# A recommendation tower: the last chunk's one-hot lookups in steps 4 to 7, and a new order in the head and the early steps

## The diff under test

Chunk 3's one-hot columns are made in steps 4 to 6 and looked up in steps 5 to 7; chunk 2's are made in steps 1 to 3. Chunk 3's lookups write to columns 128 to 463 of `top_ps`, beside the second layer's sums in columns 0 to 127, without the start flag. The first `z2` waits for chunk 2's hot copy alone, and `top1` for chunk 3's. ScalarE copies h1 of steps 1 to 3 ahead of the second part, and spreads the rows before the sums' third copy; TensorE places the rows before `layer_lo`. In step 0 the lookups stand behind the placing of block 1, and six `keep_warm` matmuls stand in step 1. In the head, the loads of W0 go to the queue of SyncE behind the spread of the first hot rows, and the work on W0 stands behind the one-hot columns of chunk 0. VectorE's helper functions and `keep_warm` also move up in the file, unchanged; that is left out below.

```diff
-MADE = {0: [(1, 4), (1, 5), (1, 6)], 1: [(2, 0), (2, 1), (2, 2), (2, 3), (2, 4)],
-        2: [(2, 5), (2, 6), (3, 0), (3, 1), (3, 2)], 3: [(3, 3), (3, 4), (3, 5), (3, 6)]}
+MADE = {0: [(1, 4), (1, 5), (1, 6)], 1: [(2, 0), (2, 1)], 2: [(2, 2), (2, 3), (2, 4)], 3: [(2, 5), (2, 6)],
+        4: [(3, 0), (3, 1)], 5: [(3, 2), (3, 3), (3, 4)], 6: [(3, 5), (3, 6)]}
+LOOKED_UP = {0: MADE[0], 2: MADE[1], 3: MADE[2], 4: MADE[3], 5: MADE[4], 6: MADE[5], 7: MADE[6]}
+TAKEN_OUT = {0: 1, 4: 2, 7: 3}
 
 DENSE_STEP = CHUNK_BLOCKS + 2
-LOOKED_UP = {0: MADE[0], 2: MADE[1], 3: MADE[2][:2], 4: MADE[2][2:] + MADE[3]}
-TAKEN_OUT = {0: 1, 3: 2, 4: 3}
 IN_HEAD = [(1, 0), (1, 1), (1, 2), (1, 3)]
...
-        hot_ps = top_ps[:, 0:HOT_COLS].rearrange("p (s u d) -> p s u d", s=PARTS, u=HOT)
+        def hot_ps(c):
+            first = CHUNK if c == CHUNKS - 1 else 0
+            return top_ps[:, first:first + HOT_COLS].rearrange("p (s u d) -> p s u d", s=PARTS, u=HOT)
...
-            sp.dma_start(id_rest_sb[:], id_rest).then_inc(rest_ids_loaded, DMAS_IN)
             sp.wait_ge(rows_saved, DMAS_IN)
             rows_on_all = rows_dram.rearrange("u b -> (u b)")[None, :].broadcast_to([P, HOT * BATCH]) \
                 .rearrange("p (u b) -> p u b", u=HOT)
             sp.dma_start(hot_all[:, :, 0:CHUNK], rows_on_all[:, :, 0:CHUNK]) \
                 .then_inc(first_rows_spread, DMAS_IN)
+            sp.dma_start(w0_ab_sb[:], w0_ab).then_inc(w0_loaded, DMAS_IN)
+            sp.dma_start(w0_ba_sb[:], w0_ba).then_inc(w0_loaded, DMAS_IN)
             sp.dma_start(hot_all[:, :, CHUNK:], rows_on_all[:, :, CHUNK:]) \
                 .then_inc(rest_rows_spread, DMAS_IN)
+            sp.dma_start(id_rest_sb[:], id_rest).then_inc(rest_ids_loaded, DMAS_IN)
+            sp.dma_start(ident_sb[:], ident).then_inc(ident_loaded, DMAS_IN)
             sp.dma_start(wtop1_dense_sb[:], wtop1_dense).then_inc(dense_loaded, DMAS_IN)
             sp.dma_start(dense_sb[:], dense).then_inc(dense_loaded, DMAS_IN)
...
             for u in range(HOT):
                 one_hot_columns(0, u)
+            dve.wait_ge(w0_loaded, 2 * DMAS_IN)
+            nc.vector.tensor_tensor(w0_ab_sb[:], w0_ab_sb[:], w0_ba_sb[:], ALU.add) \
+                .then_inc(w0_step, 1)
+            split(0, 0, True)
             dve.wait_ge(w0_step, 2)
             nc.vector.tensor_tensor(w0_lo[:], w0_ab_sb[:], w0_hi[:].bitcast(F32), ALU.subtract) \
                 .then_inc(w0_step, 1)
@@ -398,91 +490,6 @@
             nc.vector.scalar_tensor_tensor(w0_hi[:, TILES, :], w0_hi[:, TILES, :].bitcast(F32),
                                            masks_sb[:, PER_TILE + 1:PER_TILE + 2], w0_ab_sb[:, TILES, :], ALU.mult, ALU.add) \
                 .then_inc(w0_step, 1)
...
                     take_lo(n + 1, 0, False)
                 if more > 1:
                     take_rest(n + 2, k + 2, False)
+                made = MADE.get(n, ())
+                for c, u in made[:1]:
+                    one_hot_columns(c, u)
                 if more and n + 1 >= SPREAD_BY_ACT:
                     spread_rows(n + 1, k + 1)
                 if more > 1:
                     take_third(n + 2, k + 2)
                     stack_parts(n + 2, k + 2, False)
-                for c, u in MADE.get(n, ()):
+                for c, u in made[1:]:
                     one_hot_columns(c, u)
 
 
-            split(0, 0, True)
...
                     keep_top1(c, 1)
                 if more:
                     take_hi(n + 1, 0, False, [0])
+                early = n + 1 < SPREAD_BY_ACT
+                if early:
+                    spread_rows(n + 1, k + 1)
+                if n in TAKEN_OUT and c is None:
+                    keep_hot(TAKEN_OUT[n])
                 keep_sums(n - 1, k - 1, sums_c, [2])
                 if more:
                     take_hi(n + 1, 0, False, [1])
@@ -704,29 +718,27 @@
                     keep_top2(c)
                 if c is not None and k % CHUNK_BLOCKS == 3:
                     keep_z2(c)
+                    if n in TAKEN_OUT:
+                        keep_hot(TAKEN_OUT[n])
                 keep_sums(n - 1, k - 1, sums_c, [3])
+                if early:
+                    keep_h1(n, False)
                 if more > 1:
                     take_second(n + 2, k + 2)
-                if more and n + 1 < SPREAD_BY_ACT:
-                    spread_rows(n + 1, k + 1)
-                keep_h1(n, False)
-                if n in TAKEN_OUT:
-                    keep_hot(TAKEN_OUT[n])
+                if not early:
+                    keep_h1(n, False)
                 if mlp:
                     keep_y(c)
 
             def keep_hot(c):
 
                 act.wait_ge(one_hot_used, HOT * (c + 1))
-                copy(hot_sb[c][:], hot_ps).then_inc(hot_ready, 1)
+                copy(hot_sb[c][:], hot_ps(c)).then_inc(hot_ready, 1)
...
-            act.dma_start(w0_ab_sb[:], w0_ab).then_inc(w0_loaded, DMAS_IN)
-            act.dma_start(w0_ba_sb[:], w0_ba).then_inc(w0_loaded, DMAS_IN)
-            act.dma_start(ident_sb[:], ident).then_inc(ident_loaded, DMAS_IN)
...
             copy(hot_parts[:, :, 1, :], hot_left[:]).then_inc(hot_split, 1)
-            act.wait_ge(w0_step, 1)
-            copy(w0_hi[:], w0_ab_sb[:]).then_inc(w0_step, 1)
 
             act.wait_ge(one_hot_used, HOT)
             act.wait_ge(zeroed, 1 + 2 * CHUNK_BLOCKS)
             for s in range(PARTS):
-                copy(parts[0][32 * s:32 * s + 32, FREE:FREE + HOT, :], hot_ps[0:32, s]).then_inc(first_placed, 1)
+                copy(parts[0][32 * s:32 * s + 32, FREE:FREE + HOT, :], hot_ps(0)[0:32, s]).then_inc(first_placed, 1)
             take_first(0, 0, 0, True)
             keep_hot(0)
             take_second(0, 0)
+            act.wait_ge(w0_step, 1)
+            copy(w0_hi[:], w0_ab_sb[:]).then_inc(w0_step, 1)
             keep_middle(0, 0, True)
             keep_outer(0, 0, 0, True)
             keep_outer(0, 0, 1, True)
...
                 t = c * HOT + u
                 pe.wait_ge(one_hot_ready, t + 1)
                 for k in range(hot_tiles[u]):
-                    last = nc.tensor.matmul(hot_ps[:, :, u, :], one_hot[t % RING][:, k, :],
+                    last = nc.tensor.matmul(hot_ps(c)[:, :, u, :], one_hot[t % RING][:, k, :],
                                             hot_parts[:, hot_first_tile[u] + k],
-                                            start=(k == 0), stop=(k == hot_tiles[u] - 1))
+                                            start=(k == 0 and c < CHUNKS - 1),
+                                            stop=(k == hot_tiles[u] - 1 and c < CHUNKS - 1))
                 last.then_inc(one_hot_used, 1)
...
                 if fields[0] == 0:
                     pe.wait_ge(sums_ready, SUMS * CHUNK_BLOCKS * (c + 1))
                     pe.wait_ge(top_free, c + 1)
-                    pe.wait_ge(hot_ready, CHUNKS)
+                    pe.wait_ge(hot_ready, CHUNKS - 1)
...
             def top1(c, half):
                 if half == 0:
                     pe.wait_ge(z2_ready, c + 1)
+                    pe.wait_ge(hot_ready, CHUNKS)
...
+            def keep_warm(count):
+
+                for _ in range(count):
+                    nc.tensor.matmul(sums_ps[:, 0, :], select_sb[:, 0, :],
+                                     select_sb[:].rearrange("p a r -> p (a r)")[:, 0:COLS],
+                                     start=True, stop=True)
+
             def early_step(n):
...
@@ -947,11 +969,11 @@
                     layer_hi(n, h, first)
                     layer_lo(n, h)
                 layer_squares(n)
-                for c, u in LOOKED_UP[n]:
-                    look_up(c, u)
                 place_middle(n + 1, n + 1, first)
                 place_outer(n + 1, n + 1, 0, False)
                 place_rows(n + 1, n + 1)
+                for c, u in LOOKED_UP[n]:
+                    look_up(c, u)
 
...
                 some_z2(0)
                 turn(n - 1, n + 1)
                 first = n == EARLY
+                if first:
+                    keep_warm(6)
                 if not last and not first:
                     place_outer(n + 1, k + 1, 0, False)
                 layer_hi(n, 0, False)
@@ -984,6 +1008,8 @@
                 def between(phase):
                     if phase == 0:
                         layer_hi(n, 1, False)
+                        if not last:
+                            place_rows(n + 1, k + 1)
                         if mlp:
                             top1(c, 1)
                         layer_lo(n, 1)
@@ -991,8 +1017,6 @@
                             look_up(c_, u)
                         some_z2(1)
                     else:
-                        if not last:
-                            place_rows(n + 1, k + 1)
                         if mlp:
                             for m in range(M2):
                                 top2(c, m)
```

(39 more changed lines are left out.)

## What the kernel has to compute

```python
def _L0_rec_ref(input, W0, W1):
    x0 = input
    h = input
    outs = []
    for W in (W0, W1):
        Hout, P, _ = W.shape
        Hk = h.shape[1]
        Wr = W[:, :, 0].reshape(Hout, x0.shape[1], Hk)
        h = jnp.einsum('bfd,bqd,hfq->bhd', x0, h, Wr)
        outs.append(h)
    result = jnp.concatenate(outs, axis=1)
    return jnp.sum(result, axis=2)

e = jnp.stack([tbl_0[ids[:, 0]], ..., tbl_38[ids[:, 38]]], axis=1)
z = _L0_rec_ref(e, L0_rec_W0, L0_rec_W1)
z = z.reshape(z.shape[0], -1)
h = jnp.concatenate([z, dense_ctx], axis=1)
h = jnp.maximum(h @ W_top1 + b_top1, 0.0)
h = jnp.maximum(h @ W_top2 + b_top2, 0.0)
y = h @ W_top3
```

## The kernel as it stood

| what | value |
|---|---|
| median of 3 runs | 242.69 us (241.8 to 243.41) |
| profiled execution, its own time | 241.25 us |
| its span in the profile | 238.8 us |
| TensorE matmuls busy | 201.5 us (84%) |
| VectorE busy | 173.7 us (73%) |
| ScalarE busy | 155.7 us (65%) |
| GpSimd busy | 136.2 us (57%) |
| mean granted TensorE clock | 0.957 of full speed |

### Its profile

The page is one execution under the profiler, slowest core; times in us unless marked ns, Lnnn a source line. Parts: engine busy times, 40 slices in busy tenths (PEclk is TensorE's granted clock), DMA queues, the critical chain, the costliest instruction groups (busy, mean ns, idle before and its releaser), DMA issues.

```text
span 238.8 us, 4085 instructions
## 1 busy us (share of the span) xinstructions
PE 201.5 (84%) x1446; PEld 152.8 (64%) x1462; DVE 173.7 (73%) x250; ACT 155.7 (65%) x327; POOL 136.2 (57%) x132
## 2 busy tenths in 40 slices
PE   0474874959595959999899999999998999999996
PEld 0142442536454648878687778787877787878994
DVE  4588967698988875898898778989877789741000
ACT  2604737585857765787889677978787878736103
POOL 3777777777878777777777777777770000000000
PEclk9995996799979997999999999999999999999999
DMA  5661593100000101010101010000000000000000
GB/s 177 194 179 12 143 393 99 18 8 10 6 8 6 13 6 13 6 13 8 11 4 13 6 11 8 9 8 8 8 6 1 3 0 3 1 0 3 0 0 0
DMA packets 10839, 8.44 MB, mean 35 GB/s; under 512 B 6403, under 2 KB 9859, under 8 KB 10692
## 3 DMA queue, kind: packets, MB, share of 16 engines
q1 hardware_dynamic: 5864, 5.66, 7.5%
q0 software_dynamic: 4096, 1.06, 5.1%
q10 hardware_dynamic: 860, 1.48, 1.9%
HBM read 7.85 MB, written 0.01 MB: 33 GB/s over the span
## 4 chain that ended last, share of the span: by engine, by line
PE 61%; ACT 5%; DVE 5%; issue 4%; ACTq 0%; DVEq 0%
PE top_ps L904 11%; PE sums_ps L879 8%; PE h_ps L847 8%; PE h_ps L848 7%; PE h_ps L854 7%; PE h_ps L1034 4%; PE outer_ps L831 3%; PE top_ps L930 2%; PE turn_ps L870 2%; PE h_ps L842 2%; PE top_ps L917 1%; PE top_ps L922 1%; PE turn_ps L809 1%; ACT products_hi L550 1%; ACT diag L626 1%
## 5 line engine op out<-in xcount | busy, mean ns | idle before, releaser
L323 POOL DMA_INDIRECT emb<-table,rows_sb x128 | 136.0, 1063 | 42.3 <-issue 38.4
L455 DVE TENSOR_TENSOR products_lo<-products,products_hi 128x1024 fp32r<-128x1024 f32 (+1 forms) x54 | 53.2, 1007 | 22.1 <-ACT products_hi L550 19.4
L550 ACT ACTIVATE products_hi<-products 128x1024 fp32r<-128x1024 f32 (+1 forms) x54 | 46.4, 880 | 12.4 <-issue 7.6
L443 DVE TENSOR_TENSOR products<-outer_ps,kept 128x1024 f32<-128x1024 f32 x32 | 38.8, 1213 | 5.4 <-ACT kept L550 4.6
L847 PE MATMUL h_ps<-products_hi,w_hi 128*128 128x512 f32 x86 | 42.5, 494 | 0.0
L550 ACT ACTIVATE sums<-sums_ps 128x320 f32<-128x320 f32 x61 | 26.7, 437 | 15.8 <-PE sums_ps L879 14.7
L904 PE MATMUL top_ps<-sums,w_sb 128*128 128x128 f32 x234 | 32.8, 287 | 4.3 <-ACT hot_sb L550 2.7
L848 PE MATMUL h_ps<-products_hi,w_lo 128*128 128x512 f32 x86 | 34.8, 405 | 0.0
L904 PEld LDWEIGHTS top_ps<-sums,w_sb 128*128 128x128 f32 x234 | 30.6, 199 | 4.9 <-issue 4.0
L854 PE MATMUL h_ps<-products_lo,w_hi 128*128 128x512 f32 x86 | 25.9, 403 | 0.8 <-DVE products_lo L455 0.8
L879 PE MATMUL sums_ps<-diag,h1t 64*128 64x160 f32 x248 | 25.2, 322 | 0.0
(11 more groups left out here) (107 smaller groups left out, 283.4 us busy)
## 6 DMA issues: line engine op xcount, KB each, us to landing
w_sb<-w SPq DMA_DIRECT2D x1, 2496.0 KB, 10.5
emb<-table,rows_sb POOLq DMA_INDIRECT x128
wtop_sb<-wtop SPq DMA_DIRECT2D x2, 512.0 KB
parts<-hot_sb SPq DMA_DIRECT2D x45, 7.0 KB
hot_all<-rows_dram SPq DMA_DIRECT2D x1, 672.0 KB
sums<-hot_table ACTq DMA_DIRECT2D x1, 464.0 KB, 3.6
sums<-w_ab ACTq DMA_DIRECT2D x1, 448.0 KB, 4.3
sums<-w_ba ACTq DMA_DIRECT2D x1, 448.0 KB, 5.2
```

Of the source, the lines that this page charges most:

```text
L323: nc.gpsimd.indirect_dma_start(emb[k][:, j, :], None, table, bass.IndirectOffsetOnAxis(ap=rows_sb[:, n, j:j + 1], axis=0),).then_inc(gathe ...
L443: nc.vector.tensor_tensor(products[h][:, PIECES[0], :], second.broadcast_to([P, 2, COLS]), others[:, 0:2, :], ALU.mult).then_inc(product_r ...
L455: nc.vector.tensor_tensor(products_lo[h][:, tiles, :], products[h][:, tiles, :], products_hi[h][:, tiles, :].bitcast(F32), ALU.subtract).t ...
L550: return nc.scalar.activation(out_, in_, ACT.Copy)
```

## Measured

New time over old: 1.0239, so slower.

| | median | range, runs | against before, 95% interval |
|---|---|---|---|
| before | 242.25 us | 240.69 to 243.41, 4 | |
| after | 247.61 us | 247.27 to 249.21, 4 | 1.0239 (1.0163 to 1.0314) |

The change makes the kernel slower by 5.4 us in the medians. The profiled execution of after took 247.8 us, with a span of 246.0 us, against 241.25 and 238.8 us before; the two spans differ by 7.2 us, 1.8 us more than the medians do.

The account below looks back on a forecast made before the run. TensorE was taken as nearly always busy from step 5, and in steps 1 to 4 held by waits. Gains of 8 to 9 us, less 2 us for gathers and 1.7 us for lookups, left about 5 us: 237.3 us, range 233.8 to 240.8.

Parts of the forecast that it names:

- 1.5 to 2 us on each of turns 2 and 3: Steps 1 to 4: h1's copy moved ahead, rows spread in idle time and fewer columns save this much per turn.
- where ScalarE had idle time: Steps 1 to 3: spreading the rows (1.23 us) fits ScalarE's idle time, so h1's copy is no longer late.
- 8 to 9 us there and in the head: Steps 0 to 4: total gain from shorter turns, step 0, the w1 load and the hot-copy wait, before deductions.
- Fewer columns in steps 1 to 3: VectorE: two or three one-hot columns a step, 0.62 us each, instead of five (3.09 us) ahead of the next multiply.
- 1.7 us for the moved lookups: Busy region from step 5: seven columns' lookups now fall there and cost 1.7 us (1.18 us for five).
- The rival of the prediction: Steps 4 to 6 columns delay multiplies by 0.62 us each, gathers and keep-warm hold early steps: 244 us; chance 0.04.
- Step 0 and the head: Step 0: lookups no longer stand ahead of the placing for block 1, worth about 2 us.
- the load of w1: TensorE's 3.3 us wait: the load, behind the first hot copy, comes earlier by most of step 0's 2 us.
- The wait for the last hot copy: Before the second layer's first sums, TensorE's 2.7 us wait for the last chunk's hot copy goes.
- 2 us were taken off for the gathers: GpSimd's gathers, 1.37 us each, deliver block 6 no earlier than about 80.5 us, so ScalarE begins waiting: 2 us deducted.
- what lessens turn 1: Step 1: six new keep-warm matmuls stand in turn 1's way, so it gains less than turns 2 and 3.

## Afterwards

### Why the prediction was wrong

The prediction had 237.3 us, and the kernel took 247.6 us, 5.4 us more than before. The slowdown has two causes. The last chunk's one-hot columns and lookups made steps 5 to 7 5.0 us longer: with the chunk put back alone the kernel took 244.1 us. And in steps 1 to 3 ScalarE's spread of the rows was put where it has to wait for TensorE's sums, 4.0 us in all, which kept the early steps from their gain: with one more buffer for the diagonal alone the kernel took 242.7 us. With both it took 241.0 us, 0.5% faster than before. Of the 5.4 us lost, 3.5 come back with the chunk alone, and 1.8 with ScalarE's old order alone. The third buffer alone gives 4.9 us, more than the new order costs, since it also lets that order bring a part of the gain that it was made for: TensorE's waits for h1 fall to 3.7 us, below the 7.5 us before.

- **The prediction put 1.5 to 2 us on each of turns 2 and 3, because rows would be spread "where ScalarE had idle time". This step failed.** There was idle time ahead of the third copy of the sums (0.61, 0.46 and 1.33 us in steps 1 to 3 before), but it ended with the same run of TensorE's sums for which the spread must wait. The diagonal has two buffers, and the one that is written is read by the sums until late in the step. ScalarE stood idle for 0.62, 1.60 and 1.81 us ahead of the spread in steps 1 to 3 of the kernel after; then came the spread, and behind it the sums' copies, h1 and the second part of block n+2. The copy of h1 came no earlier to speak of (TensorE waited 6.8 us for it, 7.5 before). The second part, now behind h1, came later, so that the stack came later than the turn, with 0.6 us of wait each time. With ScalarE's order put back alone the kernel took 245.8 us, and the waits for the stack were gone from steps 1 to 3. With the third buffer the spread started at once and the waits for h1 fell to 3.7 us, while those for the stack stayed; steps 1 to 4 took 48.0 us against 52.7 before, and 3.9 us were gained by the end of step 4, of a forecast that had 8 to 9 us there and in the head. The Trainium skill says in "Perfetto Trace Analysis", Optimization Strategy, that the same gap repeated over a stretch can mean too few buffers; it says so of the engine that should be saturated. Here the gap stood on ScalarE, and with a third buffer the 4.0 us became 0.4 us. In "TensorE: Matmul & The Clock Gate", section "Architectural detail: the array is 16× 32×32, not 1× 128×128", the Trainium skill calls ScalarE's queue strict first-in, first-out; the trace agrees as far as it goes, since in the 1.60 us nothing behind the spread was begun.
- **Fewer columns in steps 1 to 3 were counted as part of that gain.** With the spread still waiting they bring next to nothing: steps 1 to 4 took 54.87 us with the whole chunk put back and 54.75 us without. With the third buffer the chunk's absence brings 3.9 us by two single traces and 2.8 us by the medians. A relief counts only once what stands beside it is gone.
- **The prediction took 1.7 us for the moved lookups, and left VectorE's columns to the case of a slower kernel. This term was mis-sized.** Steps 5 to 7 grew by 5.0 us. Leaving the columns out there, with the lookups kept, gave back 2.3 us; the chunk put back gave back 4.5 us. VectorE is busy 27.9 of 33.05 us in these steps before, and its free time isn't where the columns were put: one stands ahead of the diagonal, for which the turn waited 0.3 us each time, and the others ahead of the next multiply, so that TensorE waited 1.1 us for high halves in step 7, where two operations on the dense input and its weights already stood. The rival of the prediction, a delay in steps 4 to 6 by the whole of the columns, named this mechanism, though they cost 2.3 us and not their whole 4.3; its 244 us were too low, since it took the early steps as held and not as losing.
- **Step 0 and the head were to give about 2 us, and the load of w1 most of as much.** They gave 0.36 us at the first turn. The placing of block 1 did move ahead, but w1 still held TensorE (3.4 us, 3.3 before). Its load was issued at 27.72 us against 28.34, because ahead of it the first hot copy waited behind ScalarE's taking of block 0, which waited 1.21 us for block 0's gathers. The one-hot columns of chunk 0 had started 1.7 us earlier (10.99 against 12.70 us), and the gathers, paced from 4.1 us on as before, were not.
- **The wait for the last hot copy, 2.7 us, was to go, and went, but it was counted in full.** In its place TensorE waited 1.1 us for the sums, and step 4 became shorter by 1.36 us.
- **2 us were taken off for the gathers.** They hardly bound: even at 241.0 us ScalarE waited 1.3 us for gathered rows. The six keep-warm matmuls, named as what lessens turn 1, cost next to nothing: without them the kernel took 247.2 us.

What stays open: from step 9 to step 14 each step is 0.1 to 0.2 us longer than before, about 1 us in all, and with the chunk put back it stays so. Of the change only the rows' placing ahead of the low halves acts there, but it was not tried alone. In steps 1 to 3 it may cost something too: with ScalarE's old order they took 38.95 us against 37.39 before, with the last chunk's columns gone from them; that lies within what single traces of these steps differ by.

### What to carry to other kernels

Before an operation is moved into an engine's idle time, look at what ends that idle time and at every wait of the operation that is moved, that for its own output buffer among them: if both end at the same event, the move only changes the order, and puts the work behind it later. A buffer more is then a try that leaves the new order as it is, and it also shows what the rest is worth. And work that is moved out of a stretch of waits into a stretch where all engines are nearly full is paid there on each engine that it uses (here 4.5 us, where 1.7 us had been put down), so both ends of the move have to be priced.

### What the runs showed of the hardware

The low clock came back after waits of 2.1 and 2.35 us. In the kernel after TensorE waited so long ahead of the turns that open steps 2 and 3, and then 0.6 us for the stack. Its first matmuls behind that ran at the lower of the two levels (1.2 GHz; in step 3 the first pair of fp32 matmuls took 1.91 us, where a pair took 1.02 us at full clock), and the granted clock was 0.87 over each of the two steps. A gap alone doesn't settle it: in the kernel before, TensorE had waited 2.5 us ahead of step 2, and the clock stayed at 1.00 over that step. In the kernel with the third buffer the longest wait for h1 was 1.4 us; the granted clock was 0.85 and 0.86 in its steps 1 and 2, and 1.00 in steps 3 and 4. So a wait that is removed can give back more than its length: here TensorE waited 3.1 us less for h1 in steps 1 to 4, and was busy 3.6 us less with the same matmuls. How much comes back varies from one execution to the next: the same three steps took 40.78 us in one trace and 38.79 us in another, and of the 6.7 us by which steps 1 to 4 were shorter with the third buffer the medians of the whole kernel show 4.9 us.
